# Routing chain reordered and six buffers of gathered rows in an attention and expert layer

### Which function is being tuned?

```python
# attention: a linear mixing by one vector per batch (2 x 1024 tokens, D = 256)
Q, K, V = split(norm(xn) * gamma + beta) @ W_in + b_in
K, V = rotary(K), rotary(V)                       # on the first 128 columns
A = 0.5 * sum_tokens(K / |K| * V / |V|) + 0.5     # one row of 256 per batch
attn = (A * Q) @ W_out + b_out
# feed-forward: 16 experts, top 4 of each token, at most 128 tokens of one expert, the rest dropped
scores = softmax(xn @ gate_w.T);  w, i = top_k(scores, 4);  w = w / (sum(w) + 1e-20)
buf[e, slot] = token                              # slots in token order
h = xn[buf];  eout = (silu(h @ w_gate) * (h @ w_up)) @ w_down * wbuf
y = zeros.at[buf].add(eout)
shared = silu(xn @ sw_gate) * (xn @ sw_up) @ sw_down
ffn = y + shared
```

### What does the change do?

The shares of tiles 0 to 7 (eight instead of twelve) are made on GpSimd, with ScalarE's exponentials after tile 9 instead of 12; VectorE makes those of tiles 8 to 15, after the one-hots of the last group instead of before. ScalarE copies one key tile ahead of the last exponentials, and these follow it. The split of the shared down weights moves behind the first Silu, the copy of the first expert's turned rows before it, and seven of the eight squares of values before the loop behind it. There are six buffers of gathered rows instead of four, five gathers go out before the loop instead of three, and in the loop GpSimd issues a scatter ahead of the next gather and the token weights.

```diff
+XG = 6
-        ex, em, wd = ..., sb("em", [P, 3 * G, E]), ...
+        ex, em, wd = ..., sb("em", [P, 2 * G, E]), ...
-        xg, eo = sb("xg", [P, G, ROW]), sb("eo", [P, G, D])
+        xg, eo = sb("xg", [P, XG, ROW]), sb("eo", [P, G, D])
 # sync: the two saves of wd are tiles 0:2*G and 2*G:TILES (3*G before)
 # gpsimd
-            shares(0, 3 * G)
+            shares(0, 2 * G)
             def gather(e):
-                if e >= G:
-                    pool.wait_ge(eo_done, e - G + 1)
+                if e >= XG:
+                    pool.wait_ge(eo_done, e - XG + 1)
...
-            for e in range(3):
+            for e in range(XG - 1):
                 gather(e)
             for e in range(E):
+                if e:
+                    scatter(e - 1)
+                if e + XG - 1 < E:
+                    gather(e + XG - 1)
                 if e in WEIGHTS:
                     weights(WEIGHTS[e])
-                if e + 3 < E:
-                    gather(e + 3)
-                if e:
-                    scatter(e - 1)
                 if e == 2:
                     query_weights()
 # scalar
-                if t == TILES - 1:
-                    tokens_of(2)
-                    exps(3 * G, TILES, 1)
...
-                if t == 12:
-                    exps(0, 3 * G, 0)
-            for i in range(KEYS_IN, KEYS_IN + 3):
+                if t == 9:
+                    exps(0, 2 * G, 0)
+            tokens_of(2)
+            keep_keys(KEYS_IN)
+            exps(2 * G, TILES, 1)
+            for i in (KEYS_IN + 1, KEYS_IN + 2):
                 keep_keys(i)
...
-            act.wait_ge(sw_in, 64)
-            nc.scalar.activation(swd_s[:, 0:2, 0, :], ...)
-            nc.scalar.activation(swd_s[0:SC[2], 2, 0, :], ...)
...
-            for t in range(2):
-                square(t, False)
+            evac(0)
             shared(0, 0)
-            for t in range(2, 5):
-                square(t, False)
+            act.wait_ge(sw_in, 64)
+            nc.scalar.activation(swd_s[:, 0:2, 0, :], ...)
+            nc.scalar.activation(swd_s[0:SC[2], 2, 0, :], ...)
             shared_hi(0)
+            square(0, False)
             shared(1, 2)
-            evac(0)
-            for t in range(5, TILES_B):
+            for t in range(1, TILES_B):
                 square(t, False)
 # vector
-            weights(3 * G, TILES)
             one_hots(3)
+            weights(2 * G, TILES)
...
+            shared_mid(0, 0)
             down_rest()
-            shared_mid(0, 0)
             shared_lo(0)
 # tensor: turn_rows waits for and reads buffer e % XG (e % G before)
```

More of the change, by code:

```diff
@@ L142, in layer @@
         mask16 = sb("mask16", [P, TILES, E], F16)
-        ex, em, wd = sb("ex", [P, TILES, E]), sb("em", [P, 3 * G, E]), sb("wd", [P, TILES, E])
+        ex, em, wd = sb("ex", [P, TILES, E]), sb("em", [P, 2 * G, E]), sb("wd", [P, TILES, E])
         zsum, esum, einv = sb("zsum", [P, TILES]), sb("esum", [P, TILES]), sb("einv", [P, TILES])
@@ L195, in layer @@
             sem(n) for n in ("zero_set", "ones_set", "table_set", "pads_saved", "ysum_set", "xn_saved", "wd_saved"))
-        ew_in, gath = sems("ew_in", G), sems("gath", G)
+        ew_in, gath = sems("ew_in", G), sems("gath", XG)
         bn_done, ag_done, ve_done, rr_done, vv_done, v2_done, v2_pool, pow_done, first_done, norm_done = (
@@ L298, in _ @@
             sp.wait_ge(wd_pool, 1)
-            sp.dma_start(rows_v[:, 0:3 * G, D:ROW], wd[:, 0:3 * G, :]).then_inc(wd_saved, 16)
+            sp.dma_start(rows_v[:, 0:2 * G, D:ROW], wd[:, 0:2 * G, :]).then_inc(wd_saved, 16)
             sp.wait_ge(wd_done, 1)
-            sp.dma_start(rows_v[:, 3 * G:TILES, D:ROW], wd[:, 3 * G:TILES, :]).then_inc(wd_saved, 16)
+            sp.dma_start(rows_v[:, 2 * G:TILES, D:ROW], wd[:, 2 * G:TILES, :]).then_inc(wd_saved, 16)
             sp.wait_ge(sw_hi, 3)
@@ L338, in _ @@
             pool.memset(minus_row[:, 0:1], -1.0).then_inc(ones_set, 1)
-            pool.memset(einv[:, 0:3 * G], -1.0).then_inc(tails_set, 1)
+            pool.memset(einv[:, 0:2 * G], -1.0).then_inc(tails_set, 1)
             pool.memset(mid[:, :, 1, :], 0.0).then_inc(tails_set, 1)
@@ L420, in gather @@
             def gather(e):
-                if e >= G:
-                    pool.wait_ge(eo_done, e - G + 1)
-                nc.gpsimd.indirect_dma_start(out=xg[:, e % G, :], out_offset=None, in_=rows,
-                                             in_offset=bass.IndirectOffsetOnAxis(ap=idx[:, e:e + 1], axis=0)).then_inc(gath[e % G], 16)
+                if e >= XG:
+                    pool.wait_ge(eo_done, e - XG + 1)
+                nc.gpsimd.indirect_dma_start(out=xg[:, e % XG, :], out_offset=None, in_=rows,
+                                             in_offset=bass.IndirectOffsetOnAxis(ap=idx[:, e:e + 1], axis=0)).then_inc(gath[e % XG], 16)
             def scatter(e):
@@ L559, in _ @@
             shared_weights_hi(2)
-            act.wait_ge(sw_in, 64)
-            nc.scalar.activation(swd_s[:, 0:2, 0, :], swd[:, :, :], ACT.Copy).then_inc(swd_hi, 1)
-            nc.scalar.activation(swd_s[0:SC[2], 2, 0, :], swd_2[0:SC[2], :], ACT.Copy).then_inc(swd_hi, 1)
             act.wait_ge(table_set, 1)
@@ L606, in weigh @@
                 act.wait_ge(d_done, e + 1)
-                nc.scalar.activation(eo[:, j, :], bank[5][:, 0:D], ACT.Copy, scale=xg[:, j, D + e:D + e + 1]).then_inc(eo_done, 1)
+                nc.scalar.activation(eo[:, j, :], bank[5][:, 0:D], ACT.Copy, scale=xg[:, e % XG, D + e:D + e + 1]).then_inc(eo_done, 1)
             def scaled_out(b):
@@ L620, in mix_hi @@
                 nc.scalar.activation(m_s[:, b, c, 0, :], bank[M_BANK[b][c]][:, 0:D], ACT.Copy).then_inc(m_hi, 1)
-            for t in range(2):
-                square(t, False)
+            evac(0)
             shared(0, 0)
-            for t in range(2, 5):
-                square(t, False)
+            act.wait_ge(sw_in, 64)
+            nc.scalar.activation(swd_s[:, 0:2, 0, :], swd[:, :, :], ACT.Copy).then_inc(swd_hi, 1)
+            nc.scalar.activation(swd_s[0:SC[2], 2, 0, :], swd_2[0:SC[2], :], ACT.Copy).then_inc(swd_hi, 1)
             shared_hi(0)
+            square(0, False)
             shared(1, 2)
-            evac(0)
-            for t in range(5, TILES_B):
+            for t in range(1, TILES_B):
                 square(t, False)
@@ L1155, in turn_rows @@
             def turn_rows(e):
-                pe.wait_ge(gath[e % G], 16 * (e // G + 1))
+                pe.wait_ge(gath[e % XG], 16 * (e // XG + 1))
                 if e == 0:
@@ L1161, in turn_rows @@
                 for c in range(DC):
-                    last = nc.tensor.transpose(bank[4][:, c * P:(c + 1) * P], xg[:, e % G, c * P:(c + 1) * P], ident)
+                    last = nc.tensor.transpose(bank[4][:, c * P:(c + 1) * P], xg[:, e % XG, c * P:(c + 1) * P], ident)
                 last.then_inc(xt_e, 1)
```

### What does the profiler show before the change?

How to read it: one execution, slowest core, us unless ns; L and a number is a source line. 1 busy time by engine, 2 the same in 40 slices (tenths; PEclk the granted TensorE clock), 3 DMA queues, 4 the chain that set the end, 5 groups by cost and what they waited for, 6 DMA issues and landing times.

```text
span 173.8 us, 3137 instructions
## 1 busy us (share of the span) xinstructions
PE 154.6 (89%) x1005; PEld 136.0 (78%) x1005; DVE 110.9 (64%) x321; ACT 74.9 (43%) x227; POOL 98.8 (57%) x126
## 2 busy tenths in 40 slices
PE   7977897997699699999699979999999999999950
PEld 6556776996597478998478868997899888899950
DVE  1887798586447348479985686866845434374590
ACT  3034336685148988454554444526522335410000
POOL 8674599408626305599856894587444333330691
PEclk9997899999879999999999999999999999999998
DMA  5999979490101721756547656566367222226967
GB/s 156 342 375 339 542 240 335 152 274 9 23 9 39 237 94 28 168 160 162 161 70 182 160 160 122 135 160 175 66 177 190 31 30 34 30 30 177 305 230 258
DMA packets 25507, 28.53 MB, mean 164 GB/s; under 512 B 4114, under 2 KB 24563, under 8 KB 25460
## 3 DMA queue, kind: packets, MB, share of 16 engines
q1 hardware_dynamic: 21042, 22.90, 41.9%
q0 software_dynamic: 3072, 4.33, 14.7%
q10 hardware_dynamic: 1378, 1.12, 2.0%
HBM read 21.64 MB, written 8.79 MB: 175 GB/s over the span
## 4 chain that ended last, share of the span: by engine, by line
DMA 33%; PE 23%; POOL 14%; issue 9%; ACT 9%; DVE 8%; POOLq 1%; DVEq 0%; ACTq 0%; SPq 0%
DMA ysum<-eo,idx 28%; PE bank L245 5%; PE bank L1173 5%; PE bank L247 4%; PE bank L246 4%; POOL xn_all L462 3%; DMA x_all<-ysum 3%; DMA xg<-rows,idx 2%; DVE st L670 2%; ACT xt_all L493 2%; POOL zsum L402 1%; DVE xt_all L700 1%; ACT junk L523 1%; PE bank L1035 1%; PE bank L1086 1%
## 5 line engine op out<-in xcount | busy, mean ns | idle before, releaser
L431 POOL DMA_INDIRECT ysum<-eo,idx x16 | 29.3, 1830 | 27.5 <-DMA ysum<-eo,idx 24.5
L245 PE MATMUL bank<-wkvr_s,xt_all 128*128 128x256 f32 (+1 forms) x96 | 30.5, 317 | 5.3 <-DVE xt_all L700 3.1
L246 PE MATMUL bank<-wkvr_s,xt_all 128*128 128x256 f32 (+1 forms) x96 | 28.2, 294 | 0.0
L247 PE MATMUL bank<-wkvr_s,xt_all 128*128 128x256 f32 (+1 forms) x96 | 28.2, 294 | 0.0
L423 POOL DMA_INDIRECT xg<-rows,idx x16 | 20.3, 1269 | 11.1 <-DVE idx L848 4.1
L1173 PE MATMUL bank<-xgt,wgu 128*128 128x128 f32 (+1 forms) x192 | 24.0, 275 | 1.3 <-ACT xgt L588 1.3
L245 PEld LDWEIGHTS bank<-wkvr_s,xt_all 128*128 128x128 f32 x96 | 19.2, 200 | 6.9 <-DVE xt_all L700 4.1
L1173 PEld LDWEIGHTS bank<-xgt,wgu 128*128 128x128 f32 (+1 forms) x192 | 22.4, 187 | 1.7 <-issue 1.7
L245 PE MATMUL bank<-xt_all,sw_s 128*128 128x512 f32 (+1 forms) x48 | 20.8, 433 | 0.0
L246 PEld LDWEIGHTS bank<-wkvr_s,xt_all 128*128 128x128 f32 x96 | 19.2, 200 | 0.0
L247 PEld LDWEIGHTS bank<-wkvr_s,xt_all 128*128 128x128 f32 x96 | 19.2, 200 | 0.0
(11 more groups left out here) (167 smaller groups left out, 358.9 us busy)
## 6 DMA issues: line engine op xcount, KB each, us to landing
wgu<-in_w_gu SPq DMA_DIRECT2D x16, 368.0 KB, 3.3
rows<-xn_all SPq DMA_DIRECT2D x4, 512.0 KB, 6.5
wdn<-in_w_dn SPq DMA_DIRECT2D x16, 128.0 KB, 3.6
x_all<-ysum SPq DMA_DIRECT2D x4, 512.0 KB, 6.4
x_all<-in_x SPq DMA_DIRECT2D x3, 512.0 KB, 6.5
trg<-in_trig SPq DMA_DIRECT2D x1, 1024.0 KB, 5.8
out<-xn_all ACTq DMA_DIRECT2D x4, 256.0 KB, 2.7
out<-xn_all SPq DMA_DIRECT2D x4, 256.0 KB, 2.6
```

What stands on the lines that cost most here:

```text
L245: nc.tensor.matmul(dst, lt_hi, r_hi, start=start, stop=False)
L246: nc.tensor.matmul(dst, lt_hi, r_lo, start=False, stop=False)
L247: return nc.tensor.matmul(dst, lt_lo, r_hi, start=False, stop=stop)
L431: nc.gpsimd.indirect_dma_start(out=ysum, out_offset=bass.IndirectOffsetOnAxis(ap=idx[:, e:e + 1], axis=0), in_=eo[:, e % G, :], in_offset= ...
```

### What were the times without the change?

| what | value |
|---|---|
| median of 3 runs | 174.53 us (173.79 to 174.89) |
| the profiled execution: its own time, its span | 175.58 us, 173.8 us |
| busy: PE (TensorE), DVE (VectorE), ACT (ScalarE), POOL (GpSimd) | 154.6, 110.9, 74.9, 98.8 us |
| mean granted TensorE clock | 0.977 of full speed; 0.84 from 42 to 53 us, 1.00 from 53 to 157 us |
| TensorE busy from 53 to 61 us, and from 101 to 135 us | 6.44 us, 32.76 us |
| the 16 scatters: idle time of GpSimd before them | 27.5 us, 24.5 of it until the scatter before had landed |
| the last scatter: issue and landing | 152.7 us, 156.7 us |
| the chain that ended last | scatters in flight 28% of the span, PE 23%, POOL 14% |

### Did it help?

New time over old: 0.9724, so faster.

| what | before | after |
|---|---|---|
| median | 174.71 us (4 runs, 173.79 to 175.87) | 170.05 us (4 runs, 169.75 to 172.5) |
| ratio, 95% interval | | 0.9724, 0.965 to 0.9799 |
| span of the profiled execution | 173.8 us | 167.9 us |
| granted TensorE clock, 12 to 24 us and 42 to 53 us | 0.86 and 0.84 | 1.00 and 1.00 |

A forecast was written before the change was run, and what follows sets the result against it. The routing chain bounds the kernel up to the first expert, then TensorE with serial scatters just behind. Gains of 2.5, 2.0 and 0.6 us sum to 5.1; forecast 169.6 us, between 167.3 and 172.8.

The forecast's parts named there:

- 2.5 us up to the second expert's products: From the routing chain to the second expert's products: earlier indices and earlier copy of the first rows together gain 2.5 us.
- 2.0 for a late gather: In the loop: the gather starting only at 84.18 us idles TensorE before 87.22; removing this gains about 2 us.
- 0.6 for other waits: Elsewhere in the loop: other waits for gathers and outputs give about 0.6 us.
- Twelve tiles of shares on GpSimd hold up the half tables: Third slot table: TensorE waits 1.38 us for GpSimd; eight-tile shares and earlier ranks bring the indices some 1.4 us earlier.
- The first gather follows the indices: After the routing chain: the first gather, at 53.05 us before, follows the indices and comes some 1.4 us earlier too.
- The copy of the first rows ahead of the squares: First expert: most of TensorE's 1.34 us wait goes; eight squares, about 0.6 us each, before the second copy return part.
- Five gathers ahead remove the late gather's 2 us: In the loop: five gathers ahead remove TensorE's 1.83 us idle before 87.22 us, about 2 us.
- All of it reaches the end: At the end: TensorE's last product at 167.37 us and last output at 151.26 both move by all 5.1 us.
- The scatters follow TensorE and don't hold it back: Scatter chain: pitch near TensorE's own, 5.2 us, getting freer once the last gather is out two experts earlier.
- The way to the other side: Products between 53 and 61 us: a denser start halves the clock, losing 1.3 us, 175.8 us; slower has chance 0.05.

### Why the time fell by 2.8%, and where the prediction was right and wrong

The main cause is that the routing chain ends earlier: with that part alone (eight tiles of shares on GpSimd instead of twelve, VectorE's last ranks ahead of its shares, ScalarE's exponentials and key copies in the new order) the kernel took 172.05 us, ratio 0.9832 (0.9764 to 0.9899), 2.9 of the 4.8 us that the ratio 0.9724 stands for. The six buffers of gathered rows with GpSimd's new order in the loop alone gave 0.9903 (0.9853 to 0.9953), 1.7 us, and the new order around the first expert alone 1.0014 (0.9962 to 1.0065), nothing that can be told. The three add up to 4.4 us; each is uncertain by 0.9 to 1.2 us, so no help or hindrance between the parts can be told.

The prediction was 169.6 us, between 167.3 and 172.8, and faster; the median is 170.05. (The 5.1 us of its sum, off the 174.5 of before, make 169.4.) The direction and the total held, but its terms, 2.5 us up to the second expert's products, 2.0 for a late gather and 0.6 for other waits, were not all right; that the total came so close is luck, as errors cancelled.

- *Twelve tiles of shares on GpSimd hold up the half tables (GpSimd's part of the operands of the slot table); with eight, and ranks ahead of VectorE's shares, the indices come 1.4 us earlier.* The mechanism held, the size did not. Counted from the point up to which both kernels run the same program (the common point), the indices came 3.8 us earlier in the profiled pair. TensorE's wait of 1.38 us was only one part: a wait of 1.05 us for ScalarE's key copy just before it went as well, and VectorE, which had stood 2.35 us for GpSimd's shares and then made its own, began the last ranks at 42.8 us instead of 47.0. With the clock at its full level in both, 2.8 us of that are the order of the work (indices 22.3 us behind the common point with the old chain and 19.5 us with the new one).
- *The first gather follows the indices.* This failed. The shares of eight tiles are made on VectorE after the ranks and saved at 45.57 us; the save takes some 2.2 us, and the first gather goes 1.4 us after the indices stand, where it was 0.9 before. Of the 3.8 us, 3.3 reached the first gather.
- *The copy of the first rows ahead of the squares takes most of 1.34 us away, and the squares behind it give part back.* The copy did win its time, and nearly all of it went again, at a place the prediction did not name. With this order alone the first expert's products started 1.5 us sooner behind the indices, its weighted output 0.3 us sooner: ScalarE still had all eight squares ahead of the second expert's copy, and TensorE then waited 1.5 us for a shared-expert tile whose turn comes behind them. A wait had moved, not gone. (The squares themselves follow each other at 0.40 us, where the prediction had 0.6 each.) The forecast had 2.5 us at the second expert's products; there the lead was 4.8 us (65.38 us before, 59.55 after, less the 1.0 by which the whole trace after is ahead at the common point), and behind the moved wait, at the first weighted output, 3.5, no more than the 3.7 that the new routing chain alone brings there.
- *Five gathers ahead remove the late gather's 2 us and 0.6 us of others.* That held, and more. The prediction put the late gather down to the query weights and an output still to be freed; that output had been ready for 6 us, and beside the query weights the token weights stood ahead of it. With six buffers it goes out right behind the first scatter, at 65.95 instead of 84.18 us. The lead grew by 3.2 us from the first to the eighth output, since a second wait for gathered rows of 1.10 us went too.
- *All of it reaches the end.* This was the step that failed by omission: the prediction gave no price to the new place of the token weights. Putting the scatter and the gather ahead of the token weights made those late; VectorE waited 2.74 us before one accumulation and TensorE 1.61 us behind it, so that 1.6 us of the lead were lost at the eleventh output. With the token weights put first again, and the rest of the change as it is, the kernel took 168.27 us, ratio 0.9604 (0.9542 to 0.9666).
- *The scatters follow TensorE and don't hold it back.* Held at the end, where it counts: ten of the sixteen scatters still waited for the one before, but the last three waited for the output, and the chain that ended last goes through TensorE for 40% of the span (23% before). It holds no longer once the token weights are put first: there the chain that ended last runs through the last scatters, four of which wait 2.8 to 3.0 us each for the one before, and the last goes out 2.7 us behind its output.
- *The way to the other side, a clock that falls further in a denser start.* It went the other way. From 42 to 53 us the granted clock was 0.84 before and 1.00 after. The products there came 0.21 us apart for almost three microseconds before, 0.12 us otherwise, right after TensorE had stood 1.05 and 1.38 us; the new order has neither pause. The restored clock was missing from the sum as a gain, 1.0 us in the profiled pair, where the last output came 5.1 us earlier, so that the order of the work alone would account for about 4.1 (an estimate by difference). What it is worth in the medians is open: filling the second pause with products whose results are not used, all else as before, kept the clock at 1.00 in its one trace, but in another trace with the same two pauses it stayed up without them; the ratio of that kernel was 0.9987 (0.9951 to 1.0022).

### What carries over to other kernels?

When several engines hand a chain to each other, a reordering can be worth more than the one wait that the busiest engine shows: follow the chain to its last product, and look at what else has to be ready there (here a save that was hidden before). When work of an in-order engine is moved up, ask who waits for what it passes: two small instructions moved behind a scatter and a gather cost 1.8 us, where the whole change gained 4.8. A wait taken away in front of a queue of work that has to be done anyway can come back at the end of that queue, as the 1.5 us for the shared-expert tile did here.

### What did the runs show of the hardware?

The clock did not fall in every execution of the same instructions. In the stretch from 42 to 53 us it was 0.84 in the trace of before, 0.69 with only the order around the first expert changed and 1.00 with only the gathers changed, and all three have the same two pauses of TensorE, 1.0 and 1.38 us, in it. Likewise 0.86 and 1.00 from 12 to 24 us in one and the same program, with products 0.21 to 0.23 us apart for some 3 us in the first. What it cost from 42 to 53 us can be read from the time between the point up to which all kernels run the same program and the writing of the indices, with the old routing chain: 22.3 us at 1.00, 23.3 at 0.84 and 24.4 at 0.69. The three kernels with the new routing chain, which has neither of the two pauses, had 1.00 each. The Trainium skill, in its page "TensorE: Matmul & The Clock Gate", Part 1, says that the array has two rates and that how many matmuls run at the lower one differs from run to run of one kernel; these traces agree, with 0.12 and 0.21 us between products of 128x256 at the two levels, 2.4 and 1.2 GHz. A pause that has been seen at full clock is therefore not a safe pause, and a single profile can be off by one or two microseconds.

GpSimd's power is dear beside its other small operations of that chain (0.2 to 0.6 us): 2.33 us for 128x12 values before, 1.97 for 128x8 after, and 1.04 for the 128x4 of the token weights. A third fewer tiles took only 0.4 us off that instruction; it also starts some 6 us earlier (35.54 us against 42.66, less the 1.0 us by which the trace after is ahead in any case).
